# Key and value products of the third layer inside the quantised stage, first loads in another order, and wide scores from rounded parts and rests

**Trace summary.** One profiled execution on the slowest core, in us unless ns is written; L12 is line 12 of the kernel. 1 busy time (PEld: TensorE's weight loads), 2 busy tenths in 40 slices (PEclk: granted clock), 3 DMA queues, 4 the chain that ended last, 5 costly groups with the idle time before them and its releaser, 6 DMA issues.

```text
span 2604.1 us, 34993 instructions
## 1 busy us (share of the span) xinstructions
PE 2296.8 (88%) x13924; PEld 1861.6 (71%) x13930; DVE 1386.6 (53%) x2213; ACT 1232.8 (47%) x1847; POOL 495.4 (19%) x416
## 2 busy tenths in 40 slices
PE   6995999969755799899999999999898899958995
PEld 4774999946434567789999999999675444348895
DVE  2665666666686266533333333333465555356664
ACT  3432777734355343344444454444433355526663
POOL 2001788710000000000000000000002100027882
PEclk9996999979877799899999999999999699869997
DMA  3003566620200000000000100100000000036564
GB/s 115 1 1 112 206 209 226 202 97 1 102 1 1 1 1 1 33 17 17 33 17 17 33 17 33 43 1 1 1 1 11 2 2 2 4 97 209 196 209 136
DMA packets 52077, 156.65 MB, mean 60 GB/s; under 512 B 13506, under 2 KB 30671, under 8 KB 40016
## 3 DMA queue, kind: packets, MB, share of 16 engines
q0 software_dynamic: 22080, 104.98, 12.0%
q1 hardware_dynamic: 29840, 49.48, 5.7%
HBM read 139.45 MB, written 18.38 MB: 61 GB/s over the span
## 4 chain that ended last, share of the span: by engine, by line
PE 82%; DVE 9%; issue 3%; ACT 2%; DMA 2%; SPq 1%; DVEq 0%; POOL 0%; ACTq 0%; POOLq 0%
PE PS L464 14%; PE PS L442 14%; PE PS L811 11%; PE PS L828 7%; PE PS L1299 4%; PE PS L1274 4%; PE PS L2279 2%; PE PS L1593 2%; PE PS L1613 2%; PE PS L2292 1%; PE PS L1248 1%; PE PS L2258 1%; PE PS L1286 1%; PE PS L1231 1%; PE PS L1581 1%
## 5 line engine op out<-in xcount | busy, mean ns | idle before, releaser
L582 DVE TENSOR_TENSOR L2f_hl<-L2f_h,L2f_hh 128x512 fp32r<-128x512 f32 x256 | 177.3, 693 | 453.6 <-ACT L2f_hh L516 453.6
L513 ACT ACTIVATE L2f_h<-PS,cols 128x512 f32<-128x512 f32 x256 | 176.0, 688 | 370.1 <-PE PS L442 370.1
L464 PE MATMUL PS<-L2f_w2h,L2f_hh 128*128 128x256 f32 x1024 | 290.4, 284 | 0.0
L464 PE MATMUL PS<-L2f_w2h,L2f_hl 128*128 128x256 f32 x1024 | 290.3, 283 | 0.0
L464 PE MATMUL PS<-L2f_w2l,L2f_hh 128*128 128x256 f32 x1024 | 290.3, 283 | 0.0
L266 POOL TENSOR_SCALAR var<-mv 128x4 f32<-128x4 f32 x20 | 5.6, 282 | 1102.4 <-DVE mv L220 1102.4
L442 PE MATMUL PS<-xh,L2f_w1h 128*128 128x512 f32 x512 | 203.4, 397 | 2.1 <-DVE xl L564 2.1
L464 PEld LDWEIGHTS PS<-L2f_w2l,L2f_hh 128*128 128x128 f32 x1024 | 196.3, 192 | 12.3
L442 PE MATMUL PS<-xh,L2f_w1l 128*128 128x512 f32 x512 | 203.7, 398 | 0.0
L464 PEld LDWEIGHTS PS<-L2f_w2h,L2f_hh 128*128 128x128 f32 x1024 | 195.2, 191 | 11.6
L442 PE MATMUL PS<-xl,L2f_w1h 128*128 128x512 f32 x512 | 203.2, 397 | 0.0
(11 more groups left out here) (493 smaller groups left out, 5923.5 us busy)
## 6 DMA issues: line engine op xcount, KB each, us to landing
Wff<-in_L_w SPq DMA_DIRECT2D x18, 1024.0 KB, 4.9
Wraw<-in_L_wkv SPq DMA_DIRECT2D x2, 2048.0 KB, 7.7
L0f_z<-L0f_back SPq DMA_DIRECT2D x8, 512.0 KB, 7.4
L3f_z<-L3f_back SPq DMA_DIRECT2D x8, 512.0 KB, 8.2
X<-in_x SPq DMA_DIRECT2D x1, 2048.0 KB, 9.1
Wraw<-in_L_wq SPq DMA_DIRECT2D x2, 1024.0 KB, 9.8
Wraw<-in_L_wo SPq DMA_DIRECT2D x2, 1024.0 KB, 12.4
L0f_rows<-L0f_XN SPq DMA_DIRECT2D x4, 512.0 KB, 4.8
```

The costliest lines, as they stand in the source:

```text
L464: mm = pe.matmul(out, st.hT[hi][:, n % 4, i * P:(i + 1) * P], st.w2[e % 2][wi][:, fc, :], start=(fc == 0 and i % 2 == 0 and k == 0), stop= ...
L513: act.activation(st.h32[:, n % 4, :], PS[:, n % 4, :], ACT.Gelu, bias=bias)
L582: dve.tensor_tensor(st.hT[1][:, n % 4, :], st.h32[:, n % 4, :], st.hT[0][:, n % 4, :].bitcast(F32), ALU.subtract)\
```

**Old kernel.**

| | us |
|---|---|
| median of 3 runs | 2610.52 |
| profiled execution, its own time | 2605.94 |
| its span | 2604.1 |
| TensorE busy in the span | 2296.8 (88%) |
| VectorE, ScalarE, GpSimd busy | 1386.6, 1232.8, 495.4 |
| first attention stage, first score | 56.30 |
| last batch of the quantised stage, start of one tile's peak to the next | 847.38 to 857.34 |
| TensorE busy in 940 to 1060 | 119.80 of 120 |
| VectorE, ScalarE, GpSimd busy in 940 to 1060 | 77.05, 42.41, 3.79 of 120 |
| TensorE granted clock in 840 to 870, and in 940 to 1060 | 0.66, 1.00 |

**Reference program.**

```
x = x + L0_xattn(layernorm(x), ctx)         # heads of 64, gated
x = x + L0_ffn(layernorm(x))                # 8 experts, best 2 of each row
x = x + L1_xattn(layernorm(x), ctx)         # heads of 16
x = x + L1_ffn(layernorm(x))                # quantised linear, conv, silu, quantised linear
x = x + L2_xattn(layernorm(x), ctx, mask)   # heads of 64, bool mask
x = x + L2_ffn(layernorm(x))                # 8 experts, all computed, router bias br
x = x + L3_xattn(layernorm(x), ctx, mask)   # heads of 16, int mask
x = x + L3_ffn(layernorm(x))                # self attention, then routed experts

def L0_or_L2_xattn(xn, ctx):                # H = 16, d = 64
    q = (xn @ w_q) split in heads           # 256 -> 1024
    k, v = (ctx @ w_kv) split in heads      # 256 -> 2 x 1024
    attn = softmax(q k^T / 8)               # 512 x 64 a head
    return (attn v) @ w_out + b_out
```

**Change tried.**

- The scores of layers 0 and 2 are made from rounded parts and rests. ScalarE writes A rounded and once more as it is (`raw`), GpSimd subtracts to get the rest `AL`; the norm writes `xh` and `xl` in place of `xF`.
- The value folds of the first batch come after the first score, the key folds before the norm.
- Layer 2's key and value products are issued inside the quantised stage, two a batch, through its TP banks; in the same stage a tile's turning (`turn`) is issued right behind the tile before's `back`.
- First loads: context and key weights come first, X later; the context is loaded once and doubled on GpSimd.
- The router's bias is added by VectorE as it reads the logits, no longer by a product on TensorE in each tile; the buffers of the dense stage lie in another order.
- The routed stages wait for each batch's returned rows by itself.

```diff
         def scores(n):   # cross_tensor
...
-                        mm = pe.matmul(out, xF[:, c, q], st.A[b % 2][:, c, h, :], start=(c == 0),
-                                       stop=(c == DC - 1 and not st.mask), skip_group_check=True)
+                        for k, (x, a) in enumerate(((xh, st.A), (xh, st.AL), (xl, st.A))):
+                            mm = pe.matmul(out, x[:, c, q], a[b % 2][:, c, h, :], start=(c == 0 and k == 0),
+                                           stop=(c == DC - 1 and k == 2 and not st.mask), skip_group_check=True)
...
             scores(0)
+            for k in range(4):
+                fold("v", k)
...
-            for fc in range(st.nc):
-                out = begin()
...
+            if not st.ahead:
+                for fc in range(st.nc):
+                    end(key_products(pe, st, fc, begin()))
             pe.wait_ge(*sg.at("wo_loaded", 16))
             pe.wait_ge(*sg.at("wq_loaded", 16))
-            for kind, n in st.uses[at[0]:]:
-                if kind == "out" or n >= 4:
-                    break
-                fold(kind, n)
+            for k in range(4):
+                fold("a", k)
+            pe.wait_ge(st.x_from[0], st.x_from[1] + T)
...
+        def key_products(pe, st, fc, out):
+
+            for v in range(2):
+                for c in range(DC):
+                    mm = pe.matmul(out[:, v * 256:(v + 1) * 256], st.Wkv[:, c, v * st.F + fc * P:v * st.F + (fc + 1) * P], CT[:, c, :, 0, :],
+                                   start=(v == 0 and c == 0), stop=(c == DC - 1), skip_group_check=True)
+            return mm
+
+        def key_copies(act, st, fc, bank):
+
+            half = [bank[:, v * 256:(v + 1) * 256].rearrange("p (b k) -> p b k", b=B) for v in range(2)]
+            act.activation(st.kT[:, fc, :, :], half[0], ACT.Copy)
+            return act.activation(st.vT[:, fc, :, :], half[1], ACT.Copy)
...
         def read(u):     # cross_scalar
...
-                    ins = act.activation(st.A[b % 2][:, c, h, :], bank, ACT.Copy)
+                    act.activation(st.A[b % 2][:, c, h, :], bank, ACT.Copy)
+                    if n >= 2:
+                        act.wait_ge(*sg.at("a_low", n - 1))
+                    ins = act.activation(st.raw[:, n % 2, :], bank, ACT.Copy)
...
         def cross_pool(pool, st):
-            norm_pool(pool, st.norm)
+            sg = st.sig
+
+            def fold_low(n):
+                b, (c, h) = n // 4, divmod(n % 4, 2)
...
+                pool.tensor_tensor(st.AL[b % 2][:, c, h, :], st.raw[:, n % 2, :], st.A[b % 2][:, c, h, :].bitcast(F32), ALU.subtract)\
+                    .then_inc(sg("a_low"), 1)
+
+            if st.x_from is x0:
+                for n in range(4):
+                    fold_low(n)
+            norm_rstd(pool, st.norm)
+            if st.x_from is not x0:
+                for n in range(4):
+                    fold_low(n)
+            norm_low(pool, st.norm)
+            for n in range(4, 4 * B):
+                fold_low(n)
...
+            def keys(fc):    # bit_tensor
+                take()
...
+                key_products(pe, ahead, fc, TP[:, 0, :]).then_inc(ahead.sig("kv_full"), 1)
+                tp_free[0] = ahead.sig.at("kv_read", fc + 1)
...
-                    if s:
-                        if j % 2 == 0:
-                            turn(m)
-                        else:
-                            back(m)
+                    if s and j % 2:
+                        back(m)
+                        if j + 1 < HC:
+                            turn(m + 1)
+                    if s and j in (0, 2) and ahead is not None:
+                        keys(2 * (s - 1) + j // 2)
...
                 if s + 1 < B:
                     up(HC * (s + 1))
+                if s < B:
+                    turn(BT * s)
             down(T - 1)
...
-                    mm = pe.matmul(out, onesF[0:1, :], col("L2_br", 0, 1, E), start=False, stop=True, skip_group_check=True)
...
+            dve.tensor_tensor(st.L[:, :, :], PS[:, 3, 0:T * E].rearrange("p (t e) -> p t e", e=E), br[:, None, :].to_broadcast([P, T, E]), ALU.add)\
+                .then_inc(sg("lt_read"), 1)
...
-                if b % 2 == 0:
-                    dve.wait_ge(*sg.at(f"z_loaded{b // 2}", 64))
+                dve.wait_ge(*sg.at(f"z_loaded{b}", 32))
...
         def _(sp):
+            for c in range(DC):
+                sp.dma_start(CT[:, c, :, 0, :], d["ctxT"][c * P:(c + 1) * P, :].rearrange("p (b k) -> p b k", b=B)).then_inc(ctx_loaded, 16)
+            sp.dma_start(s0.Wkv, s0.w["kv"]).then_inc(s0.sig("wkv_loaded"), 16)
             sp.dma_start(cst[:, :], d["consts"]).then_inc(loaded, 16)
-            sp.dma_start(X[:, :, :], d["x"].rearrange("(t p) c -> p t c", p=P)).then_inc(x_loaded, 16)
...
             sp.dma_start(gate[:, 0:1], d["L0_gate"].partition_broadcast(P)).then_inc(glob("gate_loaded"), 16)
-            cross_sync(sp, s0, None)
+            sp.dma_start(X[:, :, :], d["x"].rearrange("(t p) c -> p t c", p=P)).then_inc(x_loaded, 16)
+            cross_sync(sp, s0, None, True)
```

More of the change, by code:

```diff
@@ L276, in norm_pool, with norm_low @@
                 assert go.n == steps * (b + 1), go.n
-            if not n.split:
-                return
+        def norm_pool(pool, n):
+            norm_rstd(pool, n)
+            if n.split:
+                norm_low(pool, n)
+        def norm_low(pool, n):
+            sg = n.sig
             with pool.Fori(0, B // 2) as bo:
@@ L338, in dense_buffers @@
             st.w1, st.w2 = [None, None], [None, None]
-            for u in range(2):
-                st.w1[u] = [ar(f"{name}_w1{x}{u}", [P, DC, 1024], F32R) for x in "hl"]
-                st.w2[u] = [ar(f"{name}_w2{x}{u}", [P, 8, D], F32R) for x in "hl"]
             st.hT = [ar(f"{name}_h{x}", [P, 4, S], F32R) for x in "hl"]
             st.h32 = ar(f"{name}_h32", [P, 4, S], F32)
+            for k, u in (1, 1), (1, 0), (2, 0), (2, 1):
+                shape = [P, DC, 1024] if k == 1 else [P, 8, D]
+                (st.w1 if k == 1 else st.w2)[u] = [ar(f"{name}_w{k}{x}{u}", shape, F32R) for x in "hl"]
             st.L, st.rexp, st.rank = (ar(f"{name}_{n}", [P, T, E], F32) for n in ("L", "rexp", "rank"))
@@ L404, in router @@
                     for c in range(DC):
-                        pe.matmul(out, st.xf[b % 2][:, c, i * P:(i + 1) * P], gw_sb[:, c, :], start=(t == 0 and c == 0), stop=False,
-                                  skip_group_check=True)
-                    mm = pe.matmul(out, onesF[0:1, :], col("L2_br", 0, 1, E), start=False, stop=True, skip_group_check=True)
+                        mm = pe.matmul(out, st.xf[b % 2][:, c, i * P:(i + 1) * P], gw_sb[:, c, :], start=(t == 0 and c == 0), stop=(c == DC - 1),
+                                       skip_group_check=True)
                 mm.then_inc(sg("lt_full"), 1)
@@ L1127, in cross_uses @@
         def cross_uses(st):
-            uses = [("kv", fc) for fc in range(st.nc)]
+            uses = [] if st.ahead else [("kv", fc) for fc in range(st.nc)]
             fold = lambda b: [("a", 4 * b + k) for k in range(4)] + [("v", 4 * b + k) for k in range(4)]
@@ L1144, in cross_uses, with cross_buffers @@
             return uses, plan
-        def cross_buffers(name, at, dh, w, x_from, kind, gamma=None, beta=None, mask=None, gated=False):
+        def cross_buffers(name, at, dh, w, x_from, kind, gamma=None, beta=None, mask=None, gated=False, ahead=None):
             st = Cross()
+            st.ahead = ahead is not None
             st.name, st.dh, st.G, st.F = name, dh, P // dh, H * dh
@@ L1155, in cross_buffers @@
             ar = Arena(nc, at)
[L1156 to L1160, removed]
+            kv, first = (Arena(nc, x) for x in ahead) if ahead is not None else (ar, ar)
+            st.kT = kv(f"{name}_kT", [P, st.nc, B, SK], F32)
+            st.vT = kv(f"{name}_vT", [P, st.nc, B, SK], F32)
+            st.kbd = first(f"{name}_kbd", [P, st.nc, st.G, SK], F32)
+            st.vbd = first(f"{name}_vbd", [P, st.nc, st.G, SK], F32)
+            st.A = [(ar if v else first)(f"{name}_A{v}", [P, DC, 2, HALF], F32R) for v in range(2)]
+            low = Arena(nc, WRAW_AT + DC * F * 4)
+            st.AL = [low(f"{name}_AL{v}", [P, DC, 2, HALF], F32R) for v in range(2)]
+            assert low.at <= WRAW_AT + DC * 3 * F * 4
+            st.raw = first(f"{name}_raw", [P, 2, HALF], F32)
+            assert ahead is None or first.at <= BIT_AT
             st.VW = ar(f"{name}_VW", [P, 2, CHUNKS, D], F32)
@@ L1168, in cross_buffers @@
             st.end = max(ar.at, before.at)
+            assert ahead is None or st.end <= ahead[1], (st.end, ahead)
             st.mx, st.sm, st.rc = (small[:, 2 * j:2 * j + 2, :] for j in range(3))
-            st.norm = Norm(kind, x_from, X, xn, xf, gamma=gamma, beta=beta, plain=True)
+            st.norm = Norm(kind, x_from, X, xn, xf, gamma=gamma, beta=beta)
             st.uses, st.plan = cross_uses(st)
@@ L1175, in cross_buffers @@
```

(69 more changed lines are left out.)

35 lines of the change are left out of this document (14 added, 21 removed).

**After the run.** Run time went down by 0.84%.

The changed kernel takes 2587.74 us (median of 6 runs, 2582.81 to 2589.23), the kernel before in runs beside it 2608.43 us. The ratio is 0.9916, 95% interval 0.9892 to 0.994: 20.7 us faster. The forecast was 48 us.

What follows compares the result with a forecast made beforehand. It took TensorE to set the pace of the first and third attention stages once scores start, and an engine chain the third's lead-in; 2610.5 - 18 - 21 - 6 - 3 - 3 + 3 = 2562 us, range 2538 to 2588.

Steps and rivals of the forecast that it cites:

- Lead-in of layer 2: Third attention stage, before its first score: key and value products move into the quantised stage; 18 us saved.
- Scores: First and third attention stages: three rounded products replace each four-byte one, 0.66 us a tile, 21 us saved for both.
- Layer 0's lead-in: First attention stage: earlier weights offset by GpSimd's rests, first score stays near 56.30 us, value folds follow; 3 us lost.
- Quantised stage: Last tiles' 9.9 us repeat: next tile's turning leaves the chain, eight key products with copies come in; 3 us saved.
- Router: Bias product, 0.5 us in each of 16 tiles, goes; 6 us saved, less if it hides.
- Routed ends: Finer waits at the two routed ends; 3 us saved.
- The way to slower: VectorE and ScalarE, waiting in order for key products and rests, lose more than TensorE gains: 2630 us; slower 0.03.

**Why the direction was right and the size was wrong.**

The prediction said 2562 us, 48 us faster; the kernel takes 2587.74 us against 2608.43 before, 20.7 us faster. The time lies inside the range of 2538 to 2588, at its upper end, but the gain is less than half of the one forecast.

**Main cause.** Two parts carry the gain. With the key and value products of layer 2 put back behind the quantised stage the kernel took 2598.85 us, 11.1 us more; with the router's bias product put back, 2598.35 us, 10.6 us more. The gain stays at less than half of the forecast mainly because the rounded parts, counted on as its largest term, cost more in the lead-ins than they gain in the tiles. With four-byte scores put back the tiles beside which the next batch is folded took 12.4 us more, but the first score came 19.3 us earlier in layer 0 and 5.5 us earlier in layer 2, and the kernel took 2581.1 us, 6.6 us less. The earlier turning of the quantised stage's tiles loses too: with the tiles turned where they were turned before, the stage was 4.9 us shorter and the kernel took 2582.15 us, 5.6 us less. The slowest runs of the changed kernel (2582.81 to 2589.23 us) lie under the fastest of the first two kernels (2591.32 and 2593.3). With the last two they overlap (2580.05 to 2584.98 and 2581.58 to 2583.3), so these two losses rest on the lengths of the stages more than on the whole times.

The new order of the first loads, with the value folds moved behind the first score, gains: with four-byte scores put back layer 0 reached its first score at 41.8 us, where the kernel before needed 56.3. The rounded parts give all of these 14.5 us back, and 4.8 us more. No run divides the 14.5 us between the loads and the folds.

The five steps judged next come to 28.2 us of gain between the two profiled executions; the other stretches lost 5.1 us, 5.0 us of it in stages with the same code or nearly so (experts of layer 0 and attention of layer 1 +1.8, attention of layer 3 +2.3, last stage +0.9), and 23.1 us are left.

**Lead-in of layer 2: 18 us forecast, 13.4 measured.** The mechanism was right: the products went into a stage with idle TensorE time, and the first score came 19.1 us behind the last tile of X, not 37.8. That gains 18.7 us; the term had taken 16 us for the lead-in and so 21 us of gain, less 3 us for the value folds. Up to the first tile added 5.3 us come back, not 3: the value folds now stand behind the first scores, and the first scores run at half clock, 0.43 us apart where later ones are 0.23.

**Scores: 21 us forecast, 12.4 measured. This step failed.** It took TensorE as the pace of all 16 tiles of a stage, and so the gain as the same in each. The gain per tile was right: 9.5 us became 8.9 in layer 0 and 9.9 became 9.3 in layer 2. But it reached only the ten tiles beside which the next batch is folded. Behind them the period is 8.3 us before and after, because VectorE's addition, statistics and weighing, then TensorE's transposes and the product with VW, form a loop of 8.26 us that holds no score product. With a third of the score products left out, tiles with folds fell to 8.3 us in layer 0 and no further. The reading behind the step, TensorE busy for 119.80 of 120 us in layer 2, was right even for tiles without folds: there TensorE's own products also took 8.26 us a tile. A full engine doesn't show how close the next loop lies, and here it lay at the same length. In layer 0 it already set the pace of these tiles before the change, with TensorE busy for 7.66 of 8 us, so the reading of layer 2 did not carry over.

**Layer 0's lead-in: 3 us lost forecast, 6.3 measured, of 19 us that the rounded parts cost.** The term had the right mechanism, GpSimd's rests ahead of the norm's statistics, and the right 8 us for the earlier weights (the first key product starts at 10.45 us, not 18.56). But it took these 8 us and the rests to cancel, where the new order wins 14.5 us and the rounded parts cost 19.3. With the statistics computed first the first score came at 53.4 us, not 61.1, and the kernel took 2579.08 us. The other 11.6 us come with what is left of the rounded parts: doubled copies on ScalarE, rests on GpSimd, and VectorE slowed beside them; what each costs is not measured.

**Quantised stage: 3 us gained forecast, 2.4 lost. This step failed in its sign.** It looked at the last batch alone, where turning the next tile early did shorten the repeat: the last five tiles took 30.3 us, not 43.2. In the first three batches the next first-layer products run beside the quantising, and the turning now stands with the turning back in front of them on TensorE, which takes its work in order. VectorE waits 35.2 us for these products, not 10.9, and the eleventh tile comes 15.3 us later. TensorE itself waits 5.2 us at the turnings for VectorE's additions. A part of the 15 us comes with the clock: the first eleven turnings take 20.1 us in all, 14.9 before, most of them now at the lower level, so some 5 us is an estimate of what they alone can add. With the old place of the turning and the key products kept, the eleventh tile came at 142.3 us, as before the change (143.0). So the eight groups of key products cost nothing there, and nothing in the last batch either (its last five tiles took 41.4 us with them, 43.2 in the kernel before without). Only behind the earlier turning, where they are 12% of the chain of work, do they cost 4.8 us: without them the last five tiles took 25.5 us, not 30.3.

**Router: 6 us forecast, 11.1 measured.** The bias product was priced at its own slots alone, and these do come to 6.3 us in 16 tiles. It also lengthened the tile's other products: at the lower clock they take 0.96 us with it between them, 0.5 us without. The router's two groups of eight tiles take 9.2 and 8.0 us with it, 3.8 and 3.5 without. With it put back the dense stage was as long as before (774.4 and 774.3 us).

**Routed ends: 3 us forecast, 3.0 measured, all in the last stage.** From the first load of returned rows to the end the last stage takes 20.5 us, not 23.5 (2560.5 to 2581.0, and 2580.6 to 2604.1); the end of layer 0's experts gained nothing (its additions to X start at 552.7 to 565.1 us before and at 553.5 to 565.9 after).

**The way to slower** that was named, VectorE and ScalarE held up in order by key products and rests, is real in two places (layer 0's lead-in and the last batch of the quantised stage), each a few us and not the 68 us it would have needed. In the score loops the granted clock stayed at 0.97 (61 to 155 us, and 899 to 1020 us).

**What to carry to other kernels.**

Price a faster product only in the tiles where TensorE sets the period: read the repeat of each kind of tile, and follow the chain between two of them, before a gain is multiplied by the number of tiles. An engine that is busy all the time sets the pace, but its busy share doesn't tell how much faster it can get before another loop takes over. Parts made for a faster product (second copies, rests, a split norm) are paid in the lead-in, one after another, and can cost more than a short loop gives back. On an in-order engine an instruction moved earlier shortens one loop and lengthens another; look at every batch in which it moves, not at the last alone.

**What the runs showed of the hardware.**

**A small product between others costs more than its slot.** Two records with one row of weights (0.52 us) made the four router records around them take 0.96 us and not 0.5, at the lower clock.

**VectorE slows beside GpSimd.** The norm's VectorE operation takes 412 ns in the median and up to 2432 ns. The longest in layer 0 was 431 ns in the kernel before and 432 ns with four-byte scores, where GpSimd makes no rests. Four of them took 5.13 us while GpSimd subtracted `xl`: the first two 2.13 and 2.43 us, about as long as one subtraction (2.35 us), the two behind the subtractions 0.40 us each.

```profile
51.64 4.69 POOL L290 TENSOR_TENSOR xl<-L0x_xf,xh 128x1024 f32 x2 [0.20 <-issue]
52.00 5.13 DVE L246 TENSOR_SCALAR L0x_xn<-X,mv,rstd 128x256 f32 x4 [2.04 <-POOL rstd L272]
```

The Trainium skill, "GPSIMD Engine Reference", section "Specifications", says that GpSimd shares its SBUF interfaces with VectorE and contends with VectorE instructions in a two-port mode or with two SBUF inputs. The trace agrees that the two contend: the slowed operations take 4.6 us, the two subtractions beside them 4.7. Which of the two cases holds here it does not show.

**The granted clock of TensorE moves stages that a change doesn't touch.** The last stage has the same code in all kernels but for the waits for returned rows at its end, and it took 625.5 us before, 626.4 after and 632 to 637 us in the six kernels with one thing altered, the longest, 636.8, with four-byte scores. In the same stretch of 40 us, from 200 us behind the stage's start, the granted clock was 1.00 after and 0.79 with four-byte scores (each answer lists span, then busy time of PE, PEld, DVE, ACT, POOL, the clock, DMA share and GB/s). The first line is of the kernel after:

```profile
2154.60:2194.60 40.00, 38.02 (x225) 19.13 (x224) 16.28 (x26) 22.57 (x42) 1.66 (x4) 1.00 0.01 2
```

The second is of the kernel with four-byte scores:

```profile
2143.10:2183.10 40.00, 38.02 (x188) 19.26 (x186) 10.45 (x20) 20.50 (x37) 1.66 (x4) 0.79 0.01 2
```

At 0.79 part of the stretch runs at 1.2 GHz in place of 2.4 GHz; busy time is the same, and fewer matmuls get done. The Trainium skill, "TensorE: Matmul & The Clock Gate", section "What's actually happening", describes a gate with these two levels, set by how busy TensorE has been; the trace of the changed kernel agrees with two levels, as its products of 512 columns follow one another every 0.43 or every 0.23 us. In both rows TensorE was busy for 38.02 of 40 us, and why the clock fell in one kernel and not in the other is not settled here. Differences of some 2 us in stages with unchanged code, as in the attention of layers 1 and 3, are taken as of this kind, and the profiled four-byte kernel, 11.5 us ahead where the last stage starts, is 1.1 us ahead at its end (2579.9 and 2581.0 us), while the medians lie 6.6 us apart.
